# The order of VectorE's work in the tail of a four-layer kernel, and one root moved to GpSimd

**Profile.** One profiled execution on the slowest core, in us unless ns is written; L12 is line 12 of the kernel. 1 busy time (PEld: TensorE's weight loads), 2 busy tenths in 40 slices (PEclk: granted clock), 3 DMA queues, 4 the chain that ended last, 5 costly groups with the idle time before them and its releaser, 6 DMA issues.

```text
span 242.6 us, 5805 instructions
## 1 busy us (share of the span) xinstructions
PE 188.6 (78%) x1390; PEld 172.2 (71%) x1390; DVE 112.3 (46%) x556; ACT 115.2 (47%) x370; POOL 100.2 (41%) x115
## 2 busy tenths in 40 slices
PE   6999988899399599897967777978989973164760
PEld 6999978899389499786956667977879962143440
DVE  6226696788816504383114233111403534605775
ACT  3645855664145454674524554466464820302241
POOL 4136143114842613334266565666623207772000
PEclk9999997997759759997999999999999998555555
DMA  6999999993713433656564646767653431311001
GB/s 201 292 304 300 330 312 274 248 282 107 220 35 101 146 82 86 182 168 179 131 140 121 176 128 143 206 157 203 186 143 94 127 86 45 96 49 30 22 22 43
DMA packets 40474, 37.60 MB, mean 155 GB/s; under 512 B 4481, under 2 KB 31003, under 8 KB 40443
## 3 DMA queue, kind: packets, MB, share of 16 engines
q1 hardware_dynamic: 33419, 29.32, 42.7%
q0 software_dynamic: 2496, 5.12, 9.7%
q10 hardware_dynamic: 4528, 2.81, 3.8%
HBM read 32.11 MB, written 5.11 MB: 153 GB/s over the span
## 4 chain that ended last, share of the span: by engine, by line
PE 56%; issue 13%; DVE 11%; ACT 7%; DMA 6%; another core or an unknown queue 3%; POOL 2%; ACTq 1%; DVEq 0%; POOLq 0%
PE bank L789 51%; DMA got<-h_rows,src_i 6%; ACT hid L708 3%; PE bank L954 3%; DVE st L1154 1%; ACT zg L731 1%; ACT gotT L698 1%; POOL got L495 1%; POOL rstd L480 1%; PE bank L800 1%; DVE zg L1443 1%; ACT xT L716 1%; PE bank L981 1%; DVE st L1390 1%
## 5 line engine op out<-in xcount | busy, mean ns | idle before, releaser
L708 ACT ACTIVATE hid<-bank,small 128x128 f32<-128x128 f32 x184 | 52.5, 374 | 42.4 <-PE bank L789 41.0
L495 POOL DMA_INDIRECT got<-h_rows,src_i x46 | 44.4, 964 | 43.1 <-PE bank L789 25.2
L789 PE MATMUL bank<-gotT,w_now 128*128 128x128 f32 x368 | 55.0, 297 | 7.1 <-issue 6.2
L789 PEld LDWEIGHTS bank<-gotT,w_now 128*128 128x128 f32 x368 | 49.3, 208 | 10.6 <-issue 9.2
L789 PE MATMUL bank<-w,hid 128*128 x368 | 50.9, 284 | 0.0
L1365 DVE TENSOR_TENSOR y_blk<-bank,b_tab 128x128 f32<-128x128 f32 x46 | 13.3, 289 | 74.3 <-PE bank L789 61.5
L789 PEld LDWEIGHTS bank<-w,hid 128*128 128x128 f32 x368 | 47.0, 200 | 0.1
L506 POOL DMA_INDIRECT w_place<-slot_rows,slot_i x32 | 30.9, 967 | 33.3 <-PE bank L954 16.6
L954 PE MATMUL bank<-ident,got 128*128 128x128 f32 x46 | 14.1, 307 | 14.8 <-DMA got<-h_rows,src_i 9.8
L650 ACT ACTIVATE act<-bank,small 128x128 f32<-128x128 f32 x64 | 18.3, 369 | 13.6 <-PE bank L789 13.6
L698 ACT ACTIVATE gotT<-bank 128x128 f32<-128x128 f32 x46 | 13.3, 289 | 20.5 <-PE bank L954 8.8
(11 more groups left out here) (206 smaller groups left out, 252.6 us busy)
## 6 DMA issues: line engine op xcount, KB each, us to landing
w_now<-in_exp_w SPq DMA_DIRECT2D x46, 256.0 KB
w_place<-in_l_wi SPq DMA_DIRECT2D x16, 256.0 KB, 5.4
w_place<-in_l_wo SPq DMA_DIRECT2D x16, 256.0 KB, 5.9
slot_rows<-y_blk SPq DMA_DIRECT2D x46, 64.0 KB
rows<-in_l_rows SPq DMA_DIRECT2D x16, 128.0 KB, 5.0
w<-in_exp_w SPq DMA_DIRECT2D x8, 256.0 KB, 5.7
x_sb<-in_x ACTq DMA_DIRECT2D x4, 256.0 KB, 5.1
h_rows<-h_row ACTq DMA_DIRECT2D x4, 256.0 KB, 3.3
```

Of the source, the lines that this page charges most:

```text
L495: g_.indirect_dma_start(got[:, n % RING, :], None, h_dram[n // BL], bass.IndirectOffsetOnAxis(ap=src_i[:, n:n + 1], axis=0))\
L708: last = a_.activation(hid[:, n % HRING, c, :], up_bank(n)[:, c * P:(c + 1) * P], ACT.Relu, bias=cols[:, bass.ds(e * FC + (R_B1 + c), 1)])
L789: return t_.matmul(out_, lhsT, rhs, start=start, stop=stop)
```

**Old kernel.**

| what | value |
|---|---|
| time, median of 3 | 228.55 us (226.99 to 232.62) |
| the profiled execution, its span | 242.6 us |
| PE busy in the span | 188.6 us (78%) |
| DVE, ACT, POOL busy | 112.3, 115.2, 100.2 us |
| window 224 to 230 us: PE, DVE, ACT busy | 4.79, 4.64, 1.66 us of 6.00 |
| granted TensorE clock in that window | 0.50 |

**Task.**

```python
x = _L0_cond_ref(x, itok_B_0_7, ...)    # expert MLP chosen by sample, residual, layer norm
x = _L1_cond_ref(x, itok_B_6_14, ...)   # norms, FiLM, top-2 routed experts: x + sum of two gated outputs
x = _L2_cond_ref(x, condB_theta, condB_phi)   # pairs of features rotated by the sample's angles
x = _L3_cond_ref(x, itok_B_0_15, ...)   # adapter chosen by sample, residual, layer norm

def _L3_cond_ref(hidden_states, domain_id, ...):
    hidden = gelu(einsum('bsd,ad->bsa', hidden_states, down_W) + down_b)
    expert_out = einsum('bsa,boa->bso', hidden, expert_W[idx]) + expert_b[idx][:, None, :]
    hidden = where(valid, expert_out, hidden) + domain_emb[idx][:, None, :]
    x = einsum('bsa,da->bsd', hidden, up_W) + up_b + hidden_states
    mu, var = mean(x), mean(square(x - mu))          # over the features
    return (x - mu) * rsqrt(var + LN_EPS) * ln_gamma + ln_beta
```

**Patch.** In the tail, `combine` of unit u+2 is issued ahead of `scale_shift3` of unit u; before it stood behind it. The scale and shift of the last two units stay at the end. The root of unit 4, the last but one, goes from VectorE's chain of small operations (`root3`) to one power on GpSimd (`power3`), issued behind its last fetch; unit 0 had that already.

```diff
+    POOL_ROOTS = (0, NU - 2)
...
             for u in range(2, NU):
                 fetch(u)
+            power3(NU - 2)
...
             def shift_of_norm3(u):
-                if u == 0:
-                    dve.wait_ge(g_rstd3, 1)
+                if u in POOL_ROOTS:
+                    dve.wait_ge(g_rstd3, POOL_ROOTS.index(u) + 1)
                 elif u < NU - 1:
                     root3(u)
...
             stats3(1)
             shift_of_norm3(1)
+            combine(2, unit(2))
             scale_shift3(1)
-            combine(2, unit(2))
             combine(3, unit(3))
-            stats3(2)
-            shift_of_norm3(2)
-            for u in range(4, NU):
-                scale_shift3(u - 2)
-                combine(u, unit(u))
-                stats3(u - 1)
-                shift_of_norm3(u - 1)
-            stats3(NU - 1)
-            shift_of_norm3(NU - 1)
-            scale_shift3(NU - 2)
-            scale_shift3(NU - 1)
+            for u in range(2, NU - 2):
+                stats3(u)
+                shift_of_norm3(u)
+                combine(u + 2, unit(u + 2))
+                scale_shift3(u)
+            for u in range(NU - 2, NU):
+                stats3(u)
+                shift_of_norm3(u)
+            for u in range(NU - 2, NU):
+                scale_shift3(u)
```

**Effect.** Faster: a run takes 3.1% less time than it did.

| what | before | changed |
|---|---|---|
| time, median of 6 | 228.23 us (226.37 to 232.62) | 222.43 us (220.17 to 224.91) |
| ratio, 95% interval | | 0.969 (0.962 to 0.976) |
| span of the profiled execution | 242.6 us | 222.7 us |
| first fetch of the tail to the end of the span | 242.6 - 199.8 = 42.8 us | 222.7 - 188.57 = 34.1 us |

The account below looks back on a forecast made before the run. No engine was taken to be full; a chain from unit to unit through VectorE, TensorE and ScalarE bounds the tail. Gains of about 2.7, 0.7 and 1.3 us sum to 4.7 us, giving 223.8 us, between 219.8 and 226.8.

Parts of the forecast that it names:

- three terms: In the tail: unit 2's statistics about 2.7 us sooner, two later steps about 0.7 us, last two units' statistics 1.3 us closer.
- This step: Unit 2's sums start directly after unit 1's root; unit 2's statistics begin about 2.7 us sooner, bounded by unit 3's fetches.
- The two later steps: 6.00 us from statistics to statistics; lose the wait for ScalarE, less what unit 4's fetches hold back: about 0.7 us together.
- The failing step: Between the last two units' statistics, root, scale and shift leave VectorE's way; TensorE sets about 3.2 us, not 4.50: 1.3 us.
- this case: The 5.60 us idle before unit 2's statistics belongs to the timed runs and goes: the gain nears 9 us.
- the other case: The idle time before unit 2's statistics stays at its hour: some 2.5 us of gain remain.
- the second term: The two later steps between statistics lose the wait for ScalarE, less unit 4's fetches: about 0.7 us for both.
- the third: Between the statistics of the last two units, 4.50 us becomes about 3.2 us, set by TensorE: 1.3 us.

**Why the prediction was right, and where its terms were off.**

Forecast were 223.8 us (219.8 to 226.8), by a gain of 4.7 us in three terms. Measured were 222.43 us in the first comparison and 223.54 us in a second one. The tail works on five groups of samples, units 1 to 5, one after the other. The main cause of the gain is that VectorE adds a unit's fetched rows before it waits for ScalarE to normalise the unit two back: with the new order alone and the root left on VectorE, the stretch from the first fetch of the tail to the end of the span is 34.1 us, as with the whole change, and with the old order and only the root moved it is 38.5 us. That is 4.4 us, from one execution of the old order and three of the new one (34.1 us in each).

- Unit 2's statistics were to come 2.7 us sooner, bounded by unit 3's fetches. They start 13.0 us behind the first fetch (201.59 - 188.57) instead of 15.6 us with the old order (205.29 - 189.68): 2.6 us, and VectorE waits 1.80 us for those fetches first. This step held. It takes for granted that VectorE does its work strictly in the order of its program, and the traces show that: in the old order unit 4's sums start behind unit 2's scale and shift, at 210.24, 20.6 us after the first fetch, though in the changed kernel, with the fetches issued at the same pace, their rows are there 16.9 us after it. The Trainium skill, "Perfetto Trace Analysis", section "Tensor Engine Instruction (MATMUL, LD_WEIGHTS)", puts it as "ACT/DVE/GPSIMD are strict FIFO", and the trace agrees.
- The two later steps were to give 0.7 us together. They went from 6.00 and 6.00 us (old order, root moved) to 5.76 and 5.17 us: 1.07 us. The wait for ScalarE, 0.88 us, left each of them; the fetches of unit 4 give back 0.54 us once. The term was too small: 0.7 of twice 0.88 us leaves about 1.1 us taken off for those fetches, twice what they held back.
- Between the statistics of the last two units, 1.3 us were expected; 4.50 became 3.70 us, 0.8 us. The failing step is what was to leave VectorE's way there: root, scale and shift, so that TensorE would set 3.2 us. In the old order only the root stood between those two statistics, and VectorE already waited for TensorE behind it (1.24 us in the profile before). TensorE's way from its first transpose of the last unit to the end of its last product is 4.50 us in both orders (217.25 to 221.75 in the old one with the root moved, 211.69 to 216.19 in the changed kernel). What changed is that unit 3's scale and shift, 0.8 us, now stand behind the last sums and ahead of unit 4's statistics, so TensorE starts that much sooner against them.
- The same step counted the root among what leaves VectorE's way. That was no gain at all: with the new order and the root on VectorE the distance is 3.71 us, and VectorE still waits 0.43 us for TensorE; with the root on GpSimd it waits 1.80 us. The old order with the root moved took 227.70 us against 227.39 (ratio 0.998, 0.993 to 1.003). From the end of the variance's addition to the shift, GpSimd's power with its two handovers takes about 0.8 us (213.43 to 214.26) and VectorE's root 2.2 us (209.65 to 211.85), but the time is spent where TensorE is awaited anyway. The Trainium skill, "GPSIMD Engine Reference", section 3.1 "Elementwise — side-by-side cycle accounting", puts an elementwise addition of 2048 fp32 elements at about twice VectorE's time on GpSimd. Here one power on a 128x2 tile stands for eleven small instructions, and its 0.71 us are the shorter time; nothing in the gain hangs on it.
- Left open was the idle time of 5.60 us before unit 2's statistics in the profile before, 2.9 us of it past the end of TensorE's product. The old order with the root moved showed 2.63 us in its place, and a stretch of 38.5 us from the first fetch to the end instead of 42.8. So the halt is not the old order's, and in none of the six later profiles does it come back, at its place or further on. Set against the profile before, the tail lost 42.8 - 34.1 = 8.7 us, near the 9 us that were named for this case, but 4.3 us of that are the halt. The 2.5 us named for the other case don't follow from the terms: 0.7 and 1.3 us make 2.0. Whether such halts stood in any of the timed runs can't be told from their times. The Trainium skill, "Perfetto Trace Analysis", section "Tensor Engine Instruction (MATMUL, LD_WEIGHTS)", says that the end of a product in a profile is worked out from its size and not observed; so the products may really have ended later. Whether they did, or their readers were held up, and by what, no run here shows.

The terms, 2.6, 1.07 and 0.8 us, make 4.5 us where the tail lost 4.4. That the forecast sum of 4.7 us comes so near is in part luck: the second term was 0.4 us too small and the third 0.5 us too large. The first comparison's larger gain, 0.031 x 228 = 7.1 us, was not met again: the whole change measured once more gave a ratio of 0.984 (0.976 to 0.992), and the new order without the root's move 0.979 (0.971 to 0.988). Where its surplus over 4.4 us came from stays open.

**What to carry to other kernels.**

In an engine that works in program order, put what another engine is waiting for ahead of what must itself first wait: the sums had all they needed while the scale and shift waited for ScalarE. Before work is moved to a free engine, look at what the next wait on the old one is for; if it ends on a third engine, shorter work there only makes the wait longer (0.43 to 1.80 us here). And where the profiled execution is longer than all timed ones, read a gain from a stretch between two events of the same kind, in more than one execution: three tails of the new order agreed within 0.1 us, while the time ahead of the tails scattered by 15 us. One execution is not enough: the two tails of the old order were 42.8 and 38.5 us, the first with a halt in it. Look at the granted clock of the stretch too: in one execution it fell sooner and cost 1.0 us at the tail's start.

**What the runs showed that was not expected.**

Two readers of TensorE's results started late in one execution. In the profile before, VectorE's statistics of unit 2 began 218.32 - 215.39 = 2.9 us behind the modelled end of the product that they read, and ScalarE's copy of unit 3, at 221.13, 5.1 us behind the modelled end of the transposes (216.01); elsewhere in the tails a reader that waits for TensorE starts within 0.1 us of it. That execution took 242.6 us, and no other profile shows the like.

The fetches of the tail are issued 1.25 us apart, and the sums start about 1.7 us after GpSimd is done with a unit's last one (203.85 to 205.50).
